# Layer 1 ahead of its loop: order of maxima, one product among them, value split and ones row moved

**Profiler page.** One profiled execution on the slowest core, in us unless ns is written; L12 is line 12 of the kernel. 1 busy time (PEld: TensorE's weight loads), 2 busy tenths in 40 slices (PEclk: granted clock), 3 DMA queues, 4 the chain that ended last, 5 costly groups with the idle time before them and its releaser, 6 DMA issues.

```text
span 473.2 us, 6136 instructions; the slowest of 8 cores (469.3 to 473.2 us)
## 1 busy us (share of the span) xinstructions
PE 443.9 (94%) x2258; PEld 294.0 (62%) x2258; DVE 279.4 (59%) x358; ACT 199.4 (42%) x326; POOL 119.9 (25%) x119
## 2 busy tenths in 40 slices
PE   1999999999999999999989898899999999999996
PEld 1676653333566888888668765334336578888874
DVE  3288745758468836444377778776664467424135
ACT  3271264577348233521563343545673755002110
POOL 6030032124135200200329688442531200000000
PEclk9999999999999999999989898879999999999999
DMA  8878922465236583222052054284522345200002
GB/s 195 255 225 255 206 95 57 101 138 179 89 55 214 97 280 112 90 89 90 7 193 89 1 134 98 47 214 122 103 91 90 113 165 180 75 1 0 1 0 89
DMA packets 31334, 54.86 MB, mean 116 GB/s; under 512 B 3701, under 2 KB 6005, under 8 KB 31306
## 3 DMA queue, kind: packets, MB, share of 16 engines
q1 hardware_dynamic: 30298, 54.40, 40.8%
q10 hardware_dynamic: 1008, 0.08, 0.2%
HBM read 40.71 MB, written 1.05 MB: 88 GB/s over the span
## 4 chain that ended last, share of the span: by engine, by line
PE 64%; issue 15%; DVE 5%; ACT 5%; POOL 4%; POOLq 3%; DMA 2%; DVEq 1%; SPq 0%; ACTq 0%
PE psum L640 9%; PE psum L644 9%; PE psum L641 9%; PE psum L834 6%; PE psum L824 5%; PE psum L842 5%; PE psum L806 4%; PE psum L672 3%; PE psum L674 3%; PE psum L673 3%; POOL sinv L1267 3%; DVE row_max L1202 2%; DMA raw<-in_mod 2%; ACT probs L1025 2%; POOLq L1266 1%
## 5 line engine op out<-in xcount | busy, mean ns | idle before, releaser
L1202 DVE TENSOR_REDUCE row_max<-psum 128x2 f32<-128x1024 f32 x64 | 75.1, 1216 | 21.0 <-PE psum L806 21.0
L1025 ACT ACTIVATE probs<-psum 128x512 f32<-128x512 f32 x128 | 66.1, 603 | 39.6 <-PE psum L824 39.6
L640 PE MATMUL psum<-h_high,w_high 128*128 128x512 f32 (+1 forms) x176 | 69.6, 396 | 1.0 <-ACT h_high L985 0.8
L641 PE MATMUL psum<-h_low,w_high 128*128 128x512 f32 (+1 forms) x168 | 65.5, 390 | 0.0
L644 PE MATMUL psum<-h_high,w_low 128*128 128x512 f32 (+1 forms) x168 | 65.5, 390 | 0.0
L672 PE MATMUL psum<-stacks,qk 128*128 128x512 f32 (+1 forms) x108 | 42.3, 392 | 0.2 <-DVE stacks L486 0.2
L674 PE MATMUL psum<-stacks,qk 128*128 128x512 f32 (+1 forms) x108 | 42.1, 390 | 0.0
L673 PE MATMUL psum<-stacks,qk 128*128 128x512 f32 (+1 forms) x108 | 42.1, 390 | 0.0
L824 PE MATMUL psum<-stacks 98*128 98x512 f32 x128 | 40.9, 440 | 0.3 <-DVE row_max L1202 0.2
L640 PEld LDWEIGHTS psum<-h_high,w_high 128*128 128x128 f32 (+1 forms) x176 | 32.8, 186 | 10.0 <-issue 2.4
L486 DVE TENSOR_TENSOR w_low<-raw,w_high 128x2048 fp32r<-128x2048 f32 (+1 forms) x15 | 34.7, 2316 | 5.9 <-ACT w_high L474 5.5
(11 more groups left out here) (154 smaller groups left out, 734.7 us busy)
## 6 DMA issues: line engine op xcount, KB each, us to landing
stacks<-qk SPq DMA_DIRECT2D x96, 128.0 KB, 2.4
raw<-in_mod SPq DMA_DIRECT2D x11, 1024.0 KB, 5.6
raw<-in_a SPq DMA_DIRECT2D x6, 1024.0 KB, 11.7
raw<-in_down SPq DMA_DIRECT2D x6, 1024.0 KB, 8.0
raw<-in_qk SPq DMA_DIRECT2D x3, 1024.0 KB, 10.4
raw<-in_v SPq DMA_DIRECT2D x2, 1024.0 KB, 8.3
raw<-in_proj SPq DMA_DIRECT2D x2, 1024.0 KB, 8.1
raw<-in_g SPq DMA_DIRECT2D x2, 1024.0 KB, 6.5
```

The lines of the kernel that those rows point to most:

```text
L640: pe.matmul(target, sh, mh, start=(i == 0), stop=False)
L641: pe.matmul(target, *((sh, ml) if stage in (None, 2) else (sl, mh)), start=False, stop=False)
L1025: act.activation(probs[:, kt % 2, h, :], bank[b], ACT.Exp, scale=SCALE).then_inc(*exped.post((l, g, kt, h)))
L1202: dve.tensor_reduce(row_max[:, g % 2, heads, qt], psum[:, b:b + 2, :], AX.X, ALU.max).then_inc(*max_read.post((l, g, qt, pair)))
```

**Old kernel.**

| | before |
|---|---|
| time, median of 3 (range) | 475.06 us (475.05 to 475.61) |
| profiled execution: time, span of the slowest core | 475.25 us, 473.2 us |
| PE (TensorE) busy | 443.9 us, 94% |
| DVE (VectorE) busy | 279.4 us, 59% |
| ACT (ScalarE) busy | 199.4 us, 42% |
| POOL (GpSimd) busy | 119.9 us, 25% |
| chain that ended last: PE, issue, DVE, ACT, POOL | 64%, 15%, 5%, 5%, 4% |
| row maxima, L1202, mean of one of 64 | 1216 ns |
| low parts of weights, L486, mean of one of 15 | 2316 ns |

**Reference program.**

```python
h = modulate(rmsnorm(x, norm1_w), sh_msa, sc_msa)
qkv = (h @ qkv_w.T).reshape(B, N, 3, H, D)          # H = 16 heads of D = 32
q, k, v = qkv[:, :, 0], qkv[:, :, 1], qkv[:, :, 2]
q, k = rmsnorm(q, q_norm_w), rmsnorm(k, k_norm_w)   # per head
q, k = rope3d(q, positions), rope3d(k, positions)   # first 30 of 32 dims
attn = softmax(q @ k.T * scale)
x = x + g_msa * ((attn @ v) @ proj_w.T + proj_b)
h2 = modulate(rmsnorm(x, norm2_w), sh_mlp, sc_mlp)
x = x + g_mlp * ((silu(h2 @ w1.T) * (h2 @ w3.T)) @ w2.T)
```

**Modification.** Four edits. The value weights of layer 1 are loaded earlier and split in layer 0's MLP after hidden chunk 15, by ScalarE and VectorE, instead of among the first products of layer 1. The ones rows beside the keys are written by two DMAs and not by a GpSimd memset. Ahead of layer 1's loop the maxima of group 0 come two query tiles in a row, with the product of key tile 3, `Q(1, 3)`, between the pairs. The runs of `occupy` are 4 and none, where they were 14 and 7.

```diff
-    order += [("qk", 1, 1)] + mods(1, SHIFT_MSA, SCALE_MSA, GATE_MSA) + [("v", 1, 0)]
+    order += [("qk", 1, 1), ("v", 1, 0)] + mods(1, SHIFT_MSA, SCALE_MSA, GATE_MSA)
...
-            s += [("ones",), ("gate_in", 3)] + [("high_part", ("v", 1, 0), c) for c in range(DC)]
+            s += [("ones",), ("gate_in", 3)]
...
-            s += Q(0, 0) + Q(0, 1) + [("rms", 0, 0), ("split", ("v", 1, 0), "parts", "dve")] + Q(0, 2)
+            s += Q(0, 0) + Q(0, 1) + [("rms", 0, 0)] + Q(0, 2)
             s += [("rms", 0, 1), ("rope", 0, 0), ("rms", 0, 2)] + Q(0, 3) + [("rope", 0, 1), ("rms", 0, 3)] + Q(1, 0) + [("rope", 0, 2)]
-            s += [Q(1, t)[0] for t in range(1, TT)] + [("rope", 0, 3), ("rms", 1, 0), ("square", 1, 1)]
-            s += [("occupy", 14, 4), q(0), k(0), ("stack", l, 0), ("rms", 1, 1), ("square", 1, 2), v(0), maximum(0, 0), v(1), ("rms", 1, 2),
-                  ("square", 1, 3), maximum(0, 1), ("rms", 1, 3), v(2), maximum(0, 2), q(1), k(1), maximum(0, 3),
-                  ("exp_table", l)]
-            s += [v(3), ("rows", l, 0, next(ring)), ("stack", l, 1), maximum(1, 0), ("rope", 1, 1), ("rope", 1, 2),
-                  ("rope", 1, 3), ("occupy", 7, O_BANK), maximum(1, 1)]
+            s += [Q(1, 1)[0], Q(1, 2)[0], ("rope", 0, 3), ("rms", 1, 0), ("square", 1, 1)]
+            s += [("occupy", 4, O_BANK), q(0), k(0), ("stack", l, 0), ("rms", 1, 1), ("square", 1, 2), v(0), maximum(0, 0),
+                  maximum(0, 1)] + [Q(1, 3)[0], maximum(0, 2), maximum(0, 3)]
+            s += [("rms", 1, 2), ("square", 1, 3), v(1), ("rows", l, 0, next(ring)), q(1), k(1),
+                  ("stack", l, 1), ("rms", 1, 3), v(2), maximum(1, 0), v(3), ("exp_table", l), ("rope", 1, 1), ("rope", 1, 2),
+                  ("rope", 1, 3), maximum(1, 1)]
...
-                      7: [("down", 0, 2)], 9: [("qk", 1, 0)], 11: [("down", 0, 3)], 13: [("qk", 1, 1)]}
+                      7: [("down", 0, 2)], 9: [("qk", 1, 0)], 11: [("down", 0, 3)], 13: [("qk", 1, 1)],
+                      15: [("v", 1, 0)]}
...
+                elif kind == "ones":
+                    sp.wait_ge(*used(("down", 0, LAST[0] // 4)))
+                    r = AROWS - KROWS
+                    for i in range(2):
+                        sp.dma_start(keys[KROWS:AROWS, i, :, :].bitcast(F32).rearrange("p h (k n) -> p (h k) n", n=HD),
+                                     ones[0:r, :].unsqueeze(1).to_broadcast([r, GH * N // HD, HD])
+                                     ).then_inc(*ones_in.post(i))
...
-                            pe.wait_ge(*ones_set.at(l))
+                            pe.wait_ge(*(ones_in.at(1) if l else ones_set.at(0)))
...
-                elif kind == "ones":
-
-                    pool.wait_ge(*used(("down", 0, LAST[0] // 4)))
-                    pool.drain()
-                    pool.memset(keys[KROWS:AROWS, :, :, :].bitcast(F32), 1.0)
-                    pool.drain().then_inc(*ones_set.post(1))
```

More of the change, by code:

```diff
@@ L381, in build_program @@
         cond_in, tables_in, stored = signal("cond_in", 16), signal("tables_in", 16), signal("stored", 16)
-        gate_in, bias_in = signal("gate_in", 16), signal("bias_in", 16)
+        gate_in, bias_in, ones_in = signal("gate_in", 16), signal("bias_in", 16), signal("ones_in", 16)
         stacked = [signal(f"stacked{i}", 16) for i in range(2)]
```

**Forecast.** Before its loop, layer 1 was taken as bound by a VectorE and GpSimd chain. Gains ahead of the loop were offset; transposes 3 us and more later, little won back, gave +3 us: 478.0 us, range 475.0 to 480.3.

**After the run.** Change in run time: +1.8%.

The changed kernel takes 483.8 us (median of 4 runs, 482.36 to 485.49), the kernel before 475.06 us (475.01 to 475.61). The ratio is 1.0176, 95% interval 1.0152 to 1.0201. The forecast was the right way, slower, but 478.0 us with a range up to 480.3; the loss is 8.7 us and not 3. Executions in which one die ran slow at a lower clock are left out of every time in this document; the kernel before had two such, at 520 and 527 us.

The account below looks back on a forecast made before the run.

Parts of the forecast that it names:

- 21 us from the last rope of half 0 to the sum of key tile 3: Ahead of layer 1's loop: `rms` of key tile 3 comes 21 us after half 0's last rope instead of 12.5.
- 2.7 us for a product of 12 matmuls: Ahead of layer 1's loop: key tile 3's product takes 2.7 us and moves behind two query tiles of maxima.
- the 285.5 to 286 foreseen: Ahead of layer 1's loop: key tile 3's sum of squares is ready at about 285.5 to 286 instead of 280.32.
- Near 307, +3 us in all.: In layer 1's loop: transposes for groups 2 and 3 start near 307 instead of 303.79, costing +3 us in all.
- little is won back: After the loop's delayed transposes: TensorE is nearly always busy, so little of the 3 us and more is recovered.
- 1.9 us from the scale beside the memset: Before layer 1's loop: without the ones-row memset, the 2.26 us VectorE scale beside it goes, shortening by 1.9 us.
- 2 us from the value split: Before layer 1's loop: the value split leaves the rms chain, shortening it by about 2 us.
- 0.8 us given back in layer 0: In layer 0: the value split stands before the last residual update and gives back about 0.8 us.
- `q(0)` 3 to 3.5 us earlier: Ahead of layer 1's loop: the shorter chain lets `q(0)` start some 3 to 3.5 us earlier.
- The loop then starts about as before: Layer 1's loop start: the 2.7 us product and 2.36 us waits per query tile leave it about as before.
- the way to the other side: Layer 1: maxima in a row and shorter chain start the loop 2 us earlier, ropes hidden, 473 us; faster 0.18.

**Why the forecast had the direction and missed the size.**

**Main cause, foreseen.** The change puts the product of key tile 3 of layer 1 and the sums of squares of key tiles 2 and 3 behind row maxima, in part behind all four query tiles of group 0. GpSimd can turn key tiles 1 to 3 only after the sum of tile 3, and needs 21 to 22 us from there; the loop's transposes of group 2 need the last one. On the slowest core the sum came at 290.46 us instead of 280.32, the last rope at 312.35 instead of 301.57, and TensorE waited 6.09 us. Putting the two sums back between the maxima, with TensorE's order untouched, took 6.2 us off (483.8 to 477.57 us). The prediction had this chain in the right order and the right sign.

**The step that failed: 21 us from the last rope of half 0 to the sum of key tile 3.** No sum for the 21 us was given; the one TensorE term beside it, 2.7 us for a product of 12 matmuls, holds at the full clock only. With products of no use put into TensorE's gaps, the granted clock was 1.00 through this stretch on all eight cores, and the interval was 20.1 us: so 21 us holds at the full clock, and only there. In the changed kernel the interval was 27.4 us on the slowest core (263.06 to 290.46) and 21.7 to 26.9 us on the others. On the slowest core TensorE ran at a granted clock of 0.50 to 0.61, the 1.2 GHz level for most of it, through v(0), the product of key tile 3 and v(1); the product of tile 3 alone took about 5.4 us. The core with 21.7 us ran the last two at 1.00 and had its sum at 286.30 us, close to the 285.5 to 286 foreseen. Holding the clock took 4.5 us off the time, to 479.31 us. So the late sum was the mechanism, and the fall of the clock is the term that was missing: 6.4 us of the interval on the slowest core, 4 to 4.5 us of the time.

What stood ahead of the falls, on the slowest core: 3.00 us of idle, then v(0) at 0.50; from 269.3 to 271.2 us the clock was 1.00 again; then gaps of 1.41 and 0.63 us in a pair of query tiles of maxima, and the product of tile 3 at 0.50. The kernel before had gaps too, 2.08 us ahead of `q(0)`, but after 3.4 us at 0.50 it ran at 1.00 up to the loop. That `occupy` was cut from 14 to 4 transposes was not in the sum at all. Which of the gaps does the harm, the one ahead of `q(0)` or those between the maxima, was not separated, and neither was the cut of `occupy`, whose 4 transposes gave way to products in the same run.

**"Near 307, +3 us in all."** On the slowest core the transposes start at 312.60, 8.8 us later than before. That little is won back held: from there to the end took 168.5 us in the mean of the eight cores and 168.0 before. It was even a little more, as behind the wait the transposes take 1.94 us where they took 1.09, and the next 5.4 us run at 0.50. The forecast had no term for this; with the sums back between the maxima, and so without the wait, the same work took 166.9 us.

**The gains, about right in sum.** The forecast had 1.9 us from the scale beside the memset, 2 us from the value split, 0.8 us given back in layer 0, and `q(0)` 3 to 3.5 us earlier. The scale fell from 2.26 to 0.17 us, and `q(0)` starts 3.6 us earlier in the mean of the cores (4.8 us between the slowest core of each). The modulation of layer 1, which follows the last residual update, starts 1.3 us later in the same mean, so what was given back in layer 0 may be nearer 1.3 than 0.8 us; the gain behind it is then larger, 4.9 us. The two parts alone, in the old order, took 470.99 against 475.21 us: a gain of 4.2 us.

**"The loop then starts about as before": missed, for the same reason.** The loop's first products start at 294.0 us in the mean of the eight cores, 3.7 us later than before (290.3). With the clock held they start at 288.5, 1.8 us earlier than before. Maxima in a row make TensorE wait for VectorE's reduction of the same banks, 1.41 + 0.63 us for a pair of query tiles, where the old order had a value product between them; with the rest of the old order kept and only the value split and the ones rows changed, the loop starts at 285.5. So the way to the other side, a loop 2 us earlier and ropes hidden for 473 us, did not come in the changed kernel, but it names what came once both causes were out: a loop start at 288.9 us, no wait for GpSimd, 473.44 us.

**The sum, by runs.** The value split and the ones rows gain 4.2 us; against them 12.8 us for the new order: about 6 for the late sums (5.9 with the clock held, 6.2 without), 4 to 4.5 for the clock (4.1 with the sums early, 4.5 without), and 2.4 left. The rest arises ahead of the loop, but its cause is not shown. With both causes taken out the kernel took 473.44 us.

The Trainium skill, TensorE: Matmul & The Clock Gate, section "What's actually happening", says that the throttled clock is the default and that activity releases it, with two levels. The rows agree: in the three stretches named, the granted clock was 0.50, 0.55 and 0.61 on the slowest core, and 1.00 once TensorE's gaps were filled, with the order of all useful work as it was.

**What to carry to other kernels.**

A step put later in one engine's list is to be followed through every engine that waits for it: here a 0.67 us sum on VectorE, moved behind 9 us of reductions, held up 21 us of GpSimd work and then TensorE. Where a chain's length is added up from matmuls, ask for each stretch what gaps stand ahead of it, and price it at both clock levels; the range should hold both. When a change has several parts, time them apart: the value split and the ones rows were worth 4.2 us here, and the loss from the new order hid it.

**What the runs showed of the hardware.**

- The same program had its clock fall on some cores and not on others. In one execution of the changed kernel the product of key tile 3 ran at 0.50 on core 7 and at 1.00 on core 2, after the same gaps of 3.0, 1.4 and 0.6 us. At the transposes of group 2 the two cores were 4.1 us apart. Uneven cores are no sign of it by themselves: the kernel before had spans 3.2 to 6.7 us apart over 16 executions, the changed kernel 3.2 to 7.1.
- Work of no use can pay: 28 matmuls of 512 columns more, in gaps, made the changed kernel 4.5 us faster. It was still 4.1 us slower than the kernel before.
- A VectorE scale of 128 x 4 elements took 2.26 us while GpSimd wrote a memset of 3.51 us and ended as that ended, and 0.17 us without the memset. The Trainium skill, SBUF — State Buffer, section "Who interferes with whom", says that VectorE and GpSimd share a pair of ports which one instruction holds until its end, and that `tensor_scalar` can need it; the two rows agree. The other way round, GpSimd's first step of the inverse root took 2.24 us while VectorE made the low part of the value weights, and 0.27 us without it. The two rows before:

```profile
247.37 2.28 DVE L486 TENSOR_TENSOR w_low<-raw,w_high 128x2048 fp32r<-128x2048 f32 x1
```

```profile
247.55 2.24 POOL L1265 TENSOR_SCALAR sinv<-ssum 128x16 f32<-128x16 f32 x1 [8.58 <-DVE ssum L1189]
```
